# VectorE's loop returns at another place, and GpSimd's scatters and residual copies move into the closing part

## The chip, the cores and the metric

The kernel runs on one core of one Trainium2 chip. The metric is the device time of one execution in microseconds (us), lower is better. Five engines of the core work side by side: TensorE (PE, its weight loads PEld), VectorE (DVE), ScalarE (ACT), GpSimd (POOL) and SyncE (SP); each runs its own list of instructions in order, and they wait for one another on semaphores.

## The reference, cut to what matters

A tower over 64 images of 145 tokens of 128 numbers: patches are embedded, then four blocks follow, each a normalization, a layer and a residual sum.

```python
h = embed(x); h = concat(cls_tok, h)                # 64 x 145 x 128
h = h + attn0(layernorm(h))                         # h1: weights adapted by one gradient step per image
h = h + trig_ffn(layernorm(h))                      # h2: cos and sin of x / wavelength from a table of 1024, silu
h = h + attn1(layernorm(h))                         # h3: one causal head, softmax, then a norm
h = h + moe(layernorm(h))                           # output, with:
def moe(x):
    t = norm(x + attention(x) @ Wo + bo)            # 8 heads of 16
    p = softmax(t @ gate_W + gate_b)                # 8 experts, the best one is taken
    e, gw = argmax(p), max(p)
    return gw * (gelu(t @ W1[e] + b1[e]) @ W2[e] + b2[e])
```

## The kernel before, in words

The images go through in 16 chunks (CHUNKS) of four images, 580 tokens, held as 5 tiles of 116 tokens. The work on a chunk is cut into stages, and one body(i) of the program runs stages of four chunks at once: the embedding of chunk i+2 (pack on GpSimd, embed on TensorE), the front of chunk i+1 (embed_out, first attention, h1), the trig layer of chunk i, the back of chunk i-1 (second attention, h3, the eight heads) and the routing of chunk i-2. Bodies go from -1 to 17. The last ones also compute the experts' tiles; the change does not touch that.

A body has 32 ticks and a closing part. The ticks are an order written out by hand: functions such as back(tick, c) and route(tick, c) hold what an engine does in which tick, and each engine runs through the ticks on its own. Waits between engines are need(engine, semaphore, steps, name, chunk): wait until the named step of the chunk is done.

What VectorE does: the trig layer takes 16 groups g of angles; trig_steps (L857, four instructions) and trig_wrap (L865, L867) make one. Groups 4 to 15 are spread over the ticks from tick 1 on; groups 0 to 3 of the next chunk are made at the end, after tick 31. embed_out in tick 2 (L805, L808) takes the embedding out of PSUM; tick 3 masks the causal scores (L874, L876); tick 14 adds up h1 (L839); ticks 23 to 30 each take a row maximum of the eight heads' scores (L924), one after another with TensorE's scores for it. Then comes the closing part. TensorE and ScalarE compute the softmax and its product with the values, image by image. softmax_end waits for the result, takes the reciprocal of the sums (L937) and multiplies (L939); y4_stats adds the output projection (L960) and normalizes; norm_out makes x3; t_out (L975) writes the router's tokens t into the buffer rows.

What GpSimd does: it packs the image patches (L589; images 0 and 1 in ticks 4 and 7, images 2 and 3 at the end of the body, after TensorE's embeddings of images 0 and 1 have made room), computes the two small steps of each norm (L562, L565), the beta addition (L609, tick 0), h1 plus bias (L574, tick 8), the output bias (L618, tick 15), h2 (L603) and the hold of h1 (L598). Two things more concern the buffer rows, of 258 numbers a token: 128 of t, 128 of the residual h3, the gate's weight and the token's number. In tick 15 route issues five indirect DMAs (L636), one a tile, that scatter the rows of chunk i-2 to the expert's place in DRAM (expert_rows). In tick 20 back waits until these have landed (need_routed) and copies h3 of chunk i-1 into rows (L624). VectorE's t_out of chunk i-1 is ordered behind that, as it waits for a step of GpSimd that comes later.

SyncE loads the images with 24 DMAs a chunk (L434); each load of an image waits for the pack that frees its buffer. In the tail it waits for scatters to have landed (chunks 0 to 13, later all).

Each engine runs bodies -1 to 2 written out and then a loop. VectorE's is at L1155, `with dve.Fori(3, CHUNKS - 1) as i: body(i)`: 12 iterations, bodies 3 to 14, and so 11 returns. The return stands behind t_out and in front of the next body's tick 0. TensorE's loop turns in the middle of a body, at tick 14 (TURN_TICK).

Of the kernel before, what the change touches and what calls it, by code (L numbers as in the profile page):

```python
# [38 lines left out]
D = 128  # L39
IMGS = 4  # L40
CHUNKS = B // IMGS
# [3 lines left out]
NT = T // TT  # L45
# [4 lines left out]
E, FF = 8, 512  # L50
# [26 lines left out]
PADS_AT = 16  # L77
RUN_TICK = 9
SCATTER_TICK = 15
TURN_TICK = 14  # L80
PLACED = 4 + E - 1 + 11 + 3
NOWHERE = 16384
# [49 lines left out]
def need(engine, sem, steps, name, chunk):  # L132

    v = value(steps, name, chunk)
    if not isinstance(v, int) or v > 0:
        engine.wait_ge(sem, v)


def vit_tower(nc, x, cls_tok, tok_W, tok_b, tok_cls, tok_pos, W_phi, b_phi, W_e, b_e, W_g, g_bias, W_psi, b_psi,
# [3 lines left out]
    with ExitStack() as ctx:  # L143
# [264 lines left out]
        def need_routed(eng, c):  # L408

            if not isinstance(c, int) or c > 0:  # L410
                eng.wait_ge(routed, 80 * c)

        def take_waits(engine, waited):

            engine.sem_inc(waited, 1)
# [109 lines left out]
        def _(pool):  # L525
# [80 lines left out]
            def back(tick, c):  # L606
                if tick == 0:
                    need(pool, n_dve, NORM_DVE, "x3", c)
                    nc.gpsimd.tensor_tensor(hb3_tok[:, :, :], h2_tok[:, :, :],  # L609
                                            beta_row[0:TT].unsqueeze(1).to_broadcast([TT, NT, D]),  # L610
                                            ALU.add).then_inc(n_pool, 1)
                if tick == 11:
                    ln(b_dve, BACK_DVE, "y", EPS, c, b_pool, BACK_POOL)
                if tick == 13:
                    ln(b_dve, BACK_DVE, "4", EPS, c, b_pool, BACK_POOL)
                if tick == 15:
                    need(pool, b_pe, BACK_PE, "x4T", c)
                    nc.gpsimd.tensor_tensor(x4b_tok[:, :, :], x4_tok[:, :, :],  # L618
                                            bo_row[0:TT].unsqueeze(1).to_broadcast([TT, NT, D]),
                                            ALU.add).then_inc(b_pool, 1)  # L620
                if tick == 20:
                    need_routed(pool, c)
                    take_waits(pool, pool_waited)
                    nc.gpsimd.tensor_copy(rows[:, :, D:2 * D], h3_tok[:, :, :]).then_inc(b_pool, 1)  # L624

            def route(tick, c, at):
                if tick == at:
                    need(pool, r_dve, ROUTE_DVE, "run", c)
                    take_waits(pool, pool_waited)
                    need(pool, b_pool, BACK_POOL, "h3copy", c)  # L630
                    take_waits(pool, pool_waited)
                    if isinstance(c, int) and c == CHUNKS - 1:
                        pool.wait_ge(padded, 16 * E * PADS)
                        take_waits(pool, pool_waited)
                    for t in range(NT):
                        nc.gpsimd.indirect_dma_start(  # L636
                            out=expert_rows, out_offset=bass.IndirectOffsetOnAxis(ap=row_index[:, t:t + 1], axis=0),
                            in_=rows[:, t], in_offset=None).then_inc(routed, 16)

            def store_tile(k):  # L640

# [19 lines left out]
            def body(i, embeds=True, fronts=True, trigs=True, backs=True, routes=True, steps={}, end_steps={}):  # L661
                for tick in range(TICKS):
                    for m in range(2):
                        if embeds and tick == 4 + 3 * m:
                            pack(m, i + 2)
                    if backs:
                        back(tick, i - 1)
                    if routes:
                        route(tick, i - 2, SCATTER_TICK if backs else RUN_TICK)
                    if fronts:  # L670
                        front(tick, i + 1)
                    for k in steps.get(tick, ()):
                        step(k)
                if trigs:
                    trig_end(i)
                    ln(n_dve, NORM_DVE, "3", EPS, i, n_pool, NORM_POOL)
                if fronts:
                    hold(i + 1)
                if embeds:
                    pack(2, i + 2)  # L680
                    pack(3, i + 2)
                if backs:
                    ln(r_dve, ROUTE_DVE, "5", EPS, i - 1, r_pool, ROUTE_POOL)
                for k in end_steps.values():
                    step(k)
# [17 lines left out]
        def _(dve):  # L703
# [244 lines left out]
            def norm_stats(c):  # L948
                need(dve, t_pool, TRIG_POOL, "h2", c)
                stats(h2_tok, "3", c, n_dve, NORM_DVE)  # L950
# [158 lines left out]
                if k >= 2:  # L1109
                    tile_end(k - 2)  # L1110

            def body(i, fronts=True, trigs=True, backs=True, routes=True, steps={}, end_steps={}, places=None):
                for tick in range(TICKS):
                    if fronts and tick == 2:
                        embed_out(i + 1)
                    if routes:
                        route(tick, i - 2)
                    if backs:
                        back(tick, i - 1)
                    if fronts:  # L1120
                        front(tick, i + 1)
                    for g in range(KB, NI):
                        if trigs and tick == STEP_TICKS[g - KB]:
                            trig_steps(i, g)
                        if trigs and tick == STEP_TICKS[g - KB] + 1:
                            trig_wrap(i, g)
                    if places and tick == places[0]:
                        placing(*places[1:])
                    for k in steps.get(tick, ()):
                        step(k)  # L1130
                for g in range(KB):
                    if fronts:
                        trig_steps(i + 1, g)
                        trig_wrap(i + 1, g)
                    if trigs and g == 0:
                        silu(i)
                    if trigs and g == 1:
                        norm_stats(i)
                if backs:
                    softmax_end(i - 1)  # L1140
                    if end_steps:
                        step(end_steps["o4"])
                    y4_stats(i - 1)
                    if end_steps:
                        step(end_steps["onT"])
                if trigs:
                    norm_out(i)
                if backs:
                    t_out(i - 1)

            body(-1, trigs=False, backs=False, routes=False)
            body(0, backs=False, routes=False)
            body(1, routes=False)
            body(2)
            with dve.Fori(3, CHUNKS - 1) as i:  # L1155
                body(i)
            body(CHUNKS - 1, fronts=False, places=(TICKS - 1, 0, EARLY, CHUNKS - 3))
            body(CHUNKS, fronts=False, trigs=False, steps={t: (k,) for t, k in STEPS_IN_TICKS.items()},
                 end_steps=STEPS_IN_END)
# [658 lines left out]
```

## Time and profile before

| what | value |
|---|---|
| median of 3 runs | 2899.67 us (2898.93 to 2900.01) |
| the profiled execution | 2909.45 us |
| its span, first to last instruction | 2907.7 us |
| TensorE busy | 2131.7 us, 73% |
| VectorE busy | 2069.7 us, 71% |
| ScalarE busy | 1662.3 us, 57% |
| GpSimd busy | 678.8 us, 23% |

Durations come from the one profiled execution. "Busy" does not count waits, register operations and branches, so neither a wait nor a stop of an engine's list of instructions shows in it. A busy share is an average over stages; which engine another one waits for is read from the waits and from the order in time. A row of a timeline has start, length, engine, line, operation, output<-inputs with their shapes, the count, and in brackets the idle time before it and what ended it. "issue" stands where no releaser is seen.

### The profile page before, as it was taken

The page shows a single profiled execution, that of the slowest core. Times are in us where ns is not written, and L with a number is a line of the kernel's source. Part 1 is how long each engine was busy: PE and PEld are TensorE (multiplying, and loading weights), DVE is VectorE, ACT ScalarE, POOL GpSimd, SP SyncE. Part 2 cuts the span into 40 slices and gives each one's busy share as a digit, 9 for nine tenths or more (in the row PEclk, how much of TensorE's full clock was granted, in tenths as well). Part 3 has the DMA queues.
Part 4 walks back from the last instruction along what each step waited for, and adds up shares of the span by engine and source line. Part 5 has one row for each costly group of instructions (what it writes and reads, how often), then busy time and mean ns, then how long its engine had stood idle before and what let it go on. Part 6 is the DMA issues. An engine that isn't in the chain of part 4 may idle for free.

```text
span 2907.7 us, 55581 instructions
## 1 busy us (share of the span) xinstructions
PE 2131.7 (73%) x20869; PEld 1388.7 (48%) x20869; DVE 2069.7 (71%) x4277; ACT 1662.3 (57%) x1512; POOL 678.8 (23%) x563
## 2 busy tenths in 40 slices
PE   3567787877777777778777777777787867677678
PEld 3434353545454544535354545444353634356467
DVE  1588878786968688796869696877879796833233
ACT  0276666665747565666657575656666666733233
POOL 1212122222223121222222222212122120214034
PEclk6687878787888787887878788878788886878589
DMA  8414030403131120403040312103030000057455
GB/s 101 55 23 49 1 50 10 50 10 40 19 38 22 18 33 9 50 10 49 10 49 10 38 22 32 27 10 42 10 50 10 1 9 1 13 137 168 101 149 149
DMA packets 166503, 121.82 MB, mean 42 GB/s; under 512 B 40343, under 2 KB 157015, under 8 KB 166224
## 3 DMA queue, kind: packets, MB, share of 16 engines
q1 hardware_dynamic: 127632, 91.57, 21.1%
q0 software_dynamic: 14336, 14.46, 1.9%
q10 hardware_dynamic: 24256, 12.00, 1.6%
q8 instruction: 185, 3.03, 0.5%
q14 instruction: 94, 0.77, 0.1%
HBM read 95.64 MB, written 23.02 MB: 41 GB/s over the span
## 4 chain that ended last, share of the span: by engine, by line
PE 35%; DVE 33%; issue 15%; ACT 6%; POOL 5%; DMA 2%; SPq 1%; DVEq 1%; ACTq 1%; POOLq 0%
DVE kbuf L857 10%; PE psum L1603 5%; PE psum L1619 5%; DVE m L924 5%; DVE kbuf L865 4%; PE psum L1494 4%; POOL rstd L565 3%; ACT trig_buf L1289 3%; PE psum L1449 3%; PE psum L1429 2%; DVE bn L785 2%; PE psum L1585 2%; DVE x_room L798 2%; PE psum L1414 2%; DMA out_dram<-trig_buf,tail_ids 2%
## 5 line engine op out<-in xcount | busy, mean ns | idle before, releaser
L1222 ACT ACTIVATE trig_buf<-kbuf 128x2320 f32<-128x2320 int16 x512 | 1067.9, 2135 | 68.7 <-PE psum L1494 57.0
L1494 PE MATMUL psum<-trig_buf,trig_w 128*32 128x290 f32 x8192 | 697.5, 469 | 84.5 <-ACT trig_buf L1222 84.0
L857 DVE TENSOR_SCALAR kbuf<-x2T,lut_s,lut_b 128x580 int16<-128x580 f32 x1024 | 577.4, 627 | 86.9 <-issue 71.1
L1494 PEld LDWEIGHTS psum<-trig_buf,trig_w 128*32 128x32 f32 x8192 | 237.2, 120 | 393.4 <-ACT trig_buf L1222 160.7
L867 DVE TENSOR_SCALAR kbuf<-kbuf 128x4640 int16<-128x4640 int16 x256 | 355.9, 1390 | 8.8
L924 DVE TENSOR_REDUCE m<-psum 73x8 f32<-73x1160 f32 (+1 forms) x128 | 173.9, 1359 | 77.7 <-PE psum L1585 77.4
L1289 ACT ACTIVATE trig_buf<-psum 73x1160 f32<-73x1160 f32 (+1 forms) x128 | 145.0, 1133 | 146.0 <-PE psum L1603 146.0
L1603 PE MATMUL psum<-qk_room 32*73 32x145 f32 (+1 forms) x2048 | 145.7, 423 | 112.4 <-ACT trig_buf L1289 104.9
L589 POOL COPY packed_room<-patch_room 96x1144 f32<-96x1144 f32 x64 | 140.0, 2189 | 319.4 <-PE psum L1429 247.5
L865 DVE TENSOR_SCALAR kbuf<-kbuf 128x2320 int16<-128x2320 int16 x256 | 209.0, 816 | 4.6
L1429 PE MATMUL psum<-packed_room,patch_w_room 96*128 96x143 f32 x1024 | 159.8, 319 | 46.4 <-POOL packed_room L589 38.8
L562 POOL TENSOR_SCALAR ve<-mv 116x5 f32<-116x5 f32 x80 | 29.7, 371 | 675.6 <-DVE mv L790 675.6
L1429 PEld LDWEIGHTS psum<-packed_room,patch_w_room 96*128 96x128 f32 x1024 | 154.5, 222 | 48.4 <-POOL packed_room L589 40.1
L1603 PEld LDWEIGHTS psum<-qk_room 32*73 32x73 f32 (+1 forms) x2048 | 94.1, 207 | 164.2 <-ACT trig_buf L1289 127.2
L603 POOL TENSOR_TENSOR h_tok<-h_hold_room,h_tok 116x640 f32<-116x640 f32 x16 | 27.6, 1723 | 579.8 <-DVE h_tok L945 579.8
L1619 PE MATMUL psum<-trig_buf,v 73*32 73x145 f32 (+1 forms) x2048 | 138.3, 448 | 20.8 <-ACT trig_buf L1289 20.8
L1590 PE MATMUL psum<-ident,m 73*128 73x73 f32 (+1 forms) x128 | 38.8, 303 | 136.0 <-DVE m L924 135.8
L565 POOL TENSOR_TENSOR rstd<-ve,minus_half 116x5 f32<-116x5 f32 x80 | 134.9, 1686 | 6.7
L636 POOL DMA_INDIRECT expert_rows<-rows,row_index x80 | 117.7, 1472 | 39.4 <-issue 38.6
L937 DVE RECIPROCAL r<-psum 116x40 f32<-116x40 f32 x16 | 6.5, 408 | 168.7 <-PE psum L1705 168.7
L646 POOL DMA_INDIRECT out_dram<-trig_buf,tail_ids x88 | 86.7, 985 | 151.6 <-DVE trig_buf L1100 132.6
L1590 PEld LDWEIGHTS psum<-ident,m 73*128 73x128 f32 (+1 forms) x128 | 19.0, 148 | 209.1 <-DVE m L924 209.1
(335 smaller groups left out, 3503.0 us busy)
## 6 DMA issues: line engine op xcount, KB each, us to landing
patch_room<-in_x_dram SPq DMA_DIRECT2D x192, 143.0 KB, 4.7
patch_room<-in_x_dram SPq DMA_DIRECT2D x192, 142.3 KB, 6.4
expert_rows<-pad_rows SPq DMA_DIRECT2D x58, 129.0 KB, 7.8
patch_room<-in_L_ffn_W_dram SPq DMA_DIRECT2D x14, 256.0 KB, 3.6
trig_w<-in_L_ffn_W_dram SPq DMA_DIRECT2D x13, 256.0 KB, 3.4
patch_room<-expert_rows SPq DMA_DIRECT2D x12, 258.0 KB, 4.0
trig_w<-expert_rows SPq DMA_DIRECT2D x11, 258.0 KB, 4.5
patch_room<-in_L_ffn_W_dram ACTq DMA_DIRECT2D x10, 256.0 KB, 4.4
```

The source lines that it names most:

```text
L565: nc.gpsimd.tensor_tensor(rstd[name][:, :], ve[name][:, :], minus_half[:, :], ALU.pow).then_inc(sem_out, 1)
L589: nc.gpsimd.tensor_copy(packed[:, m % 2].rearrange("p k (w h) -> p k w h", w=PW), patches[:, m % 2].rearrange("p w (h k t) -> p k w h t", ...
L857: i = v.tensor_scalar(kbuf[:, b, 1, j], x2T[:, :], lut_s[:, n:n + 1], lut_b[:, n:n + 1], ALU.mult, ALU.add)
L865: v.tensor_scalar(kbuf[:, b, 0], kbuf[:, b, 1], float(LUT // 4), None, ALU.add).then_inc(t_dve, 1)
L867: v.tensor_scalar(kbuf[:, b], kbuf[:, b], LUT - 1, None, ALU.bitwise_and).then_inc(t_dve, 1)
L924: v.tensor_reduce(m4[0:n, r % 2, :].rearrange("p (j e) -> p j e", j=NJ)[:, :, HD:HD + 2], bk[0:n, :, 0:2 * N].rearrange("p j (g k) -> p j ...
L1222: a.activation(trig_buf[:, g % 2, cs], kbuf[:, g % KB, cs], ACT.Sin, bias=MINUS_PI, scale=FROM_LUT).then_inc(t_act, 1)
L1289: a.activation(p4[i % 2][0:n, t].rearrange("p j g k -> p j (g k)"), bk[0:n, :, 0:2 * N], ACT.Exp, scale=float(HD) ** -0.5).then_inc(b_act, 1)
L1429: i = mm(fr[:, m // 2, NPATCH * (m % 2):NPATCH * (m % 2) + NPATCH], patch_w[:, k], packed[:, m % 2, k], start=(k == 0), stop=(k == PS // 2 ...
L1494: i = mm(acc_ps[32 * j:32 * j + 32, half, 0:HALF], trig_w[:, at:at + 32], trig_buf[:, g % 2, cs, j, HALF * half:HALF * half + HALF], start ...
L1603: k = mm(bk[0:n, j, N * g:N * g + N], k4T[rows_j, g, at + k0:at + k0 + n], q4T[rows_j, g, at:at + N], start=True, stop=True)
L1619: last = mm(acc_ps[32 * j:32 * j + 32, i % 2, N * g:N * g + N], v4[0:n, t, i, NJ * g + j], p4[i % 2][0:n, t, j, g], start=(t == 0), stop=( ...
```

## The change

On VectorE, body(i) is cut in two functions: ticks(i), the 32 ticks and the four prepared groups behind them, and closing(i), from softmax_end to t_out. The loop now runs closing(i) and then ticks(i + 1), so that its return stands in front of softmax_end. The order of VectorE's work stays as it was. The ticks of body 3 stand ahead of the loop and the closing part of body 14 behind it; the loop has 11 iterations.

On GpSimd, the scatters of chunk i-2 and the copy of h3 of chunk i-1 move, in all bodies that have a front (2 to 14 for the scatters, 1 to 14 for the copy), from ticks 15 and 20 to the closing part, behind the hold of h1 and ahead of the packs of images 2 and 3. The copy still waits until the scatters have landed, now those issued just before it. In the bodies 15 to 17 they stay in their ticks.

```diff
-            def route(tick, c, at):
-                if tick == at:
-                    need(pool, r_dve, ROUTE_DVE, "run", c)
...
+            def residual(c):
+
+                need_routed(pool, c)
+                take_waits(pool, pool_waited)
+                need(pool, b_dve, BACK_DVE, "h3", c)
+                take_waits(pool, pool_waited)
+                nc.gpsimd.tensor_copy(rows[:, :, D:2 * D], h3_tok[:, :, :]).then_inc(b_pool, 1)
+
+            def scatter(c):
+
+                need(pool, r_dve, ROUTE_DVE, "run", c)
...
+                for t in range(NT):
+                    nc.gpsimd.indirect_dma_start(
+                        out=expert_rows, out_offset=bass.IndirectOffsetOnAxis(ap=row_index[:, t:t + 1], axis=0),
+                        in_=rows[:, t], in_offset=None).then_inc(routed, 16)
...
-                    if routes:
-                        route(tick, i - 2, SCATTER_TICK if backs else RUN_TICK)
+                    if routes and not fronts and tick == (SCATTER_TICK if backs else RUN_TICK):
+                        scatter(i - 2)
+                    if backs and not fronts and tick == RESIDUAL_TICK:
+                        residual(i - 1)
...
                 if fronts:
                     hold(i + 1)
+                    if routes:
+                        scatter(i - 2)
+                    if backs:
+                        residual(i - 1)
                 if embeds:
                     pack(2, i + 2)
                     pack(3, i + 2)
...
-            with dve.Fori(3, CHUNKS - 1) as i:
-                body(i)
+            ticks(3)
+            with dve.Fori(3, CHUNKS - 2) as i:
+                closing(i)
+                ticks(i + 1)
+            closing(CHUNKS - 2)
```

## Rows read from the trace of the kernel before

**Rows 1.** The page's chain that ended last, shares of the span by engine.
```profile
PE 35%; DVE 33%; issue 15%; ACT 6%; POOL 5%; DMA 2%; SPq 1%; DVEq 1%; ACTq 1%; POOLq 0%
```

**Rows 2.** Waits: engine, line waited for: us in total, times, longest us.
```profile
DVE r L937 <- PE psum L1705: 168.7, 16, 27.6
...
PE psum L1590 <- DVE m L924: 135.8, 110, 5.6
...
DVE kbuf L857 <- issue: 71.1, 10, 8.3
...
PE psum L1414 <- DVE s L876: 59.6, 12, 6.8
```

**Rows 3.** The loop's line L1155: count, duration ns min/median/max, first and last start us.
```profile
L1155 DVEq FUSED_REGOPS  x12: 62/63/63, 544.1 to 2282.9; - x12
...
L1155 DVEq COMPARE_BRANCH  x12: 55/63/63, 696.4 to 2428.4; - x12
```

**Rows 4.** Chain in time (start us, us, what) around two returns.
```profile
1805.44 0.06 DVEq L1155
...
1815.81 0.06 DVEq L1155
...
2279.92 0.06 DVEq L1155
```

**Rows 5.** Stretches: start:end length, busy PE PEld DVE ACT POOL, clock, DMA share, GB/s.
```profile
1805.44:1815.81 10.37, 9.96 (x105) 5.87 (x93) 2.17 (x9) 8.19 (x8) 4.79 (x2) 1.00 1.18 129
2279.92:2282.90 2.98, 2.60 (x34) 1.22 (x23) 2.17 (x9) 1.31 (x3) 2.04 (x1) 1.00 0.01 3
1783.45:1793.65 10.20, 8.34 (x100) 6.06 (x96) 1.31 (x1) 3.10 (x4) 0.00 (x0) 0.50 0.00 0
1719.71:1732.30 12.59, 8.83 (x94) 4.44 (x97) 12.45 (x20) 11.28 (x9) 7.44 (x5) 0.87 0.21 49
```

**Rows 6.** Busy time by stretch, L975 to L839: two without return, ten with.
```profile
394.57:453.34 58.77, 46.55 (x413) 29.69 (x414) 54.21 (x127) 41.70 (x40) 14.53 (x10) 0.85 0.38 47
544.68:603.54 58.86, 46.50 (x413) 29.69 (x414) 54.21 (x126) 41.69 (x40) 14.52 (x10) 0.86 0.42 48
...
sum 651.47, PE 476.36 PEld 304.59 DVE 513.28 ACT 418.32 POOL 143.29; mean PE 47.64 PEld 30.46 DVE 51.33 ACT 41.83 POOL 14.33
```

**Rows 7.** Timeline, VectorE and TensorE in two closing parts.
```profile
1783.39 1.37 DVE L867 TENSOR_SCALAR kbuf<-kbuf 128x4640 int16<-128x4640 int16 x1
1793.65 0.41 DVE L937 RECIPROCAL r<-psum 116x40 f32<-116x40 f32 x1 [8.90 <-PE psum L1705]
...
1636.62 0.82 DVE L939 TENSOR_TENSOR y_tok<-psum,r 116x640 f32<-116x640 f32 x1
...
1638.30 0.66 PE L1414 MATMUL psum<-ident,y_tok 116*128 116x116 f32 x5
```

**Rows 8.** Timeline of GpSimd in body 10; all scatters' landing; waits ahead of scatters.
```profile
1719.71 1.39 POOL L636 DMA_INDIRECT expert_rows<-rows,row_index  x1 [0.21 <-issue]
...
1726.98 1.39 POOL L636 DMA_INDIRECT expert_rows<-rows,row_index  x1 [0.31 <-issue]
1732.30 0.72 POOL L624 COPY rows<-h_tok 116x640 f32<-116x640 f32 x1 [3.93 <-DMA expert_rows<-rows,row_index]
...
1777.86 0.71 POOL L598 COPY h_hold_room<-h_tok_room 116x640 f32<-116x640 f32 x1
1797.54 2.15 POOL L589 COPY packed_room<-patch_room 96x1144 f32<-96x1144 f32 x1 [18.98 <-PE psum L1429]
...
DMA to landing us min/median/max: 4.0/4.6/10.0
...
POOL expert_rows L636 <- issue: 38.6, 77, 4.1
```

**Rows 9.** Busy time by stretch, L839 to the first L924: body 1, bodies 2 to 14.
```profile
304.87:332.04 27.17, 20.14 (x201) 9.72 (x193) 25.56 (x47) 23.19 (x16) 4.97 (x4) 0.92 0.01 2
...
sum 372.08, PE 267.80 PEld 129.01 DVE 351.87 ACT 329.12 POOL 165.33; mean PE 20.60 PEld 9.92 DVE 27.07 ACT 25.32 POOL 12.72
```

More of the change, by code:

```diff
@@ L79 @@
 SCATTER_TICK = 15
+RESIDUAL_TICK = 20
 TURN_TICK = 14
@@ L620, in back @@
                                             ALU.add).then_inc(b_pool, 1)
-                if tick == 20:
-                    need_routed(pool, c)
-                    take_waits(pool, pool_waited)
-                    nc.gpsimd.tensor_copy(rows[:, :, D:2 * D], h3_tok[:, :, :]).then_inc(b_pool, 1)
-            def route(tick, c, at):
-                if tick == at:
-                    need(pool, r_dve, ROUTE_DVE, "run", c)
[L629 to L638, printed above, removed]
+            def residual(c):
[6 more added lines that the diff above has]
+                need(pool, r_dve, ROUTE_DVE, "run", c)
+                take_waits(pool, pool_waited)
+                need(pool, b_pool, BACK_POOL, "h3copy", c)
+                take_waits(pool, pool_waited)
+                if isinstance(c, int) and c == CHUNKS - 1:
+                    pool.wait_ge(padded, 16 * E * PADS)
+                    take_waits(pool, pool_waited)
+                for t in range(NT):
+                    nc.gpsimd.indirect_dma_start(
+                        out=expert_rows, out_offset=bass.IndirectOffsetOnAxis(ap=row_index[:, t:t + 1], axis=0),
+                        in_=rows[:, t], in_offset=None).then_inc(routed, 16)
             def store_tile(k):
@@ L1110, in step, with ticks @@
                     tile_end(k - 2)
-            def body(i, fronts=True, trigs=True, backs=True, routes=True, steps={}, end_steps={}, places=None):
+            def ticks(i, fronts=True, trigs=True, backs=True, routes=True, steps={}, places=None):
                 for tick in range(TICKS):
@@ L1138, in body, with closing @@
                         norm_stats(i)
+            def closing(i, trigs=True, backs=True, end_steps={}):
                 if backs:
@@ L1149, in body @@
                     t_out(i - 1)
+            def body(i, fronts=True, trigs=True, backs=True, routes=True, steps={}, end_steps={}, places=None):
+                ticks(i, fronts, trigs, backs, routes, steps, places)
+                closing(i, trigs, backs, end_steps)
             body(-1, trigs=False, backs=False, routes=False)
```

## The prediction

> **What bounds the kernel now.** I read the chain that ended last first: TensorE holds 35% of it, VectorE 33% and "issue" 15% [rows 1]. So VectorE is on the path for long stretches, and something that is no instruction is on it as well. The list of waits says where a part of that is: 71.1 us before VectorE's L857, in 10 pieces, with no releaser [rows 2]. Ten pieces of about 7 us are one per turn of a loop. The line of VectorE's loop, L1155, has 12 branches, of which 11 go back; between them the register operation that opens an iteration [rows 3]. In the chain by time the branch after body 10 stands at 1805.44 and that operation at 1815.81 [rows 4]: 10.37 us, of which the body's last arithmetic covers 2.17 us [rows 5], so some 8.2 us show as idle.
>
> Why so long is seen at the eleventh return. Its branch stands at 2279.92 [rows 4], the operation behind it at 2282.9 [rows 3]: 2.98 us. In the first case the 16 DMA engines were full (share 1.18, 129 GB/s: the image loads that packs 2 and 3 release), in the second empty (0.01) [rows 5]. So the return needs something that comes through the DMA engines, and queues behind the image loads; alone it costs 3 us.
>
> **Part 1, the return moved in front of the division.** The loop now ends after the ticks and their four prepared steps, before softmax_end waits for TensorE. The ticks of body 3 come in front of the loop and the closing part of body 14 behind it, so 10 returns remain, after the ticks of bodies 4 to 13.
>
> What goes at the old place: I don't take the 8.3 us whole, because other work is late next there. The kernel has the counterexample in itself: bodies 1 to 3 are written out, so the turns 1 to 2 and 2 to 3 have no return, with the same loads running (DMA share 0.38 and 0.42). From t_out (L975) to the h1 addition in tick 14 (L839) these take 58.77 and 58.86 us, the ten turns with a long return 651.47 in sum, 65.15 each [rows 6]. Gain 65.15 - 58.82 = 6.33 us a turn, 63 us for ten. What eats the other 2 us is in the same rows: VectorE is busy 54.2 us instead of 51.3 in a turn without return, since its first steps then fall beside GpSimd's beta addition and first pack. That is late next, and after it TensorE with v3b. The bounds: TensorE's own idle before it turns the router's tokens, put down to VectorE, is 59.6 us [rows 2] (that alone would be gained if nothing else moved), the 71.1 us are the upper end. The eleventh, short return I price at nothing: of its 2.98 us the body's last arithmetic covers 2.17 [rows 5].
>
> What it costs at the new place: the last prepared step ends with L867, 1783.39 to 1784.76; its wait is over when L867 starts, so the branch can go at 1783.45. The division's reciprocal starts at 1793.65, released by TensorE, after 8.90 us of idle [rows 7]; that idle is there in all 16 closings (168.7 us in sum [rows 2]). The stretch 1783.45 to 1793.65 has a DMA share of 0.00 [rows 5]. With 2.98 us the return is done at 1786.4, 7 us ahead. With 10.37 us it would be 1793.8, and a little later with part 2 (below). Behind the reciprocal there is a second cover: TensorE embeds an image before it turns the normalized rows; in the closing before this one VectorE has them at 1636.62 + 0.82 = 1637.44, and TensorE comes to them at 1638.30 [rows 7], 0.9 us later. Cost: nothing; at worst 10.37 us and part 2's stretching, 1783.45 + 10.37 + 1.45 - 1793.65 = 1.6 us, so 0.7 us past that cover or, without it, 1.6: 7 to 16 us in ten closings.
>
> **Part 2, scatters and copy moved on GpSimd.** Per body five scatters of 1.39 us (1719.71 to 1728.37, 8.66 us), 3.93 us for their landing, a copy of 0.72 us [rows 8]: 13.3 us, that is 12.6 until the copy starts. Nothing on GpSimd waits behind them in the ticks: h2 comes much later. But VectorE runs its angle steps beside them, and is stretched. From L839 to the first row maximum (L924) it needs 372.08 us in the 13 bodies 2 to 14, 28.62 each, 27.07 of it busy, and in body 1, which scatters nothing, 27.17, 25.56 of it busy [rows 9]: the same 47 instructions, 1.5 us longer. TensorE waits for that maximum, up to 5.6 us [rows 2], so the 1.45 us are on the path: 13 x 1.45 = 19 us. Body 1 still has the copy there (0.72 us), so I set the upper end at 0.3 us more a body, 23 us; the lower end is 0, should TensorE's part of the ticks 23 to 30 set the end.
>
> In the closing the same 13.3 us come behind the hold (1777.86 + 0.71 = 1778.57) and in front of pack 2, which waits for TensorE's first embedding until 1797.54 after 18.98 us of idle [rows 8]: done at 1778.57 + 13.3 = 1791.9, 5.7 us ahead. What queues behind them is pack 2, pack 3 and the last norm's pair; who waits for these is TensorE's last two embeddings and t_out. VectorE's prepared steps 2 and 3 are then stretched by the 1.45 us instead: L867 ends near 1786.2, still ahead of the reciprocal by 4 us with a return of 3 us. SyncE waits for the scatters only in the tail, for chunks up to 13, whose scatter stays in tick 15 of body 15, as all that follows it.
>
> The scatters run at 1.39 us each beside VectorE's steps [rows 8], so both get on, slowed. The Trainium skill (SBUF — State Buffer, Who interferes with whom) says otherwise: VectorE in its two-port modes and GpSimd lock each other out for a whole instruction, which speaks against scatters beside the last steps. If they got nothing done until VectorE rests, see rival B.
>
> **Sum.** The profiled execution took 2909.45 us (2907.7 us span and 1.75 us around it), less 63 and 19: 2827.5. The median of the runs shown is 9.8 us lower, 2899.67; I take the same saving from it: 2818 us. If profiling lengthens the loads, a return outside it may be a little cheaper than I priced.
>
> **Rivals.**
> A. The return stays expensive in its new place, as the scatters now write to DRAM just then (their stretch shows a DMA share of 0.21 and 49 GB/s [rows 5]). For it: it queues behind transfers. Against: 0.21 is far nearer to 0.01 than to 1.18. With 10.37 us: 8 to 16 us lost, 2826 to 2834.
> B. The scatters don't get on before VectorE's last step ends at 1784.76. Then 1784.76 + 13.3 = 1798.1, pack 2 is 0.6 us late in 13 closings: 8 us, 2826. Against: the 1.39 us of rows 8.
> C. The gap comes back a few instructions later, at a piece of VectorE's code that is needed in ticks 0 to 5 while the loads run. Then only part 2 is left: 2899.67 - 19 = 2881. For it: the gap at the old place was nothing else. Against: the written out turns of rows 6 run straight on under the same loads without one.
> D. Slower: GpSimd stands in the closing at the copy, until the scatters have landed, with both packs behind it. The landing took 10.0 us at most [rows 8]; if that were the rule in the closing, on top of B, and the longest gap ahead of a scatter, 4.1 us, came with it [rows 8], pack 2 would start at 1784.76 + 8.66 + 4.1 + 10.0 + 0.72 = 1808.2, 10.7 us late: 13 x 10.7 = 139 us against 82 gained, 2957. It decides from 82 / 13 = 6.3 us of lateness a body. Against: the median landing is 4.6 us, and the DMA engines are idle in the closing.
>
> **How the numbers follow.** Forecast 0.70, A 0.08, B 0.10, C 0.07, D 0.04, and 0.01 for no difference (both parts hidden elsewhere). The forecast's own terms go from 2899.67 - 71 - 23 = 2806 to 2899.67 - 60 - 0 = 2840. A and B end at 2834 with my middle terms, and at 2899.67 - 60 - 10 + 16 = 2846 with a loss of 3 us on the first and half of the second. C and D lie outside. So 2804 to 2846, with 2 us for the timing itself at the lower end. About 0.2% is what this kernel's timing can tell from no change; forecast, A, B and C are all faster by more: 0.95, within 0.2%: 0.01, slower: 0.04.
>
> **What would show it.** Right: no idle put down to "issue" in front of L857; L975 to L839 near 59 us; branch to register operation near 3 us in the closing, and the reciprocal still released by TensorE; L839 to L924 near 27 us; pack 2 still released by TensorE. Wrong: idle before the reciprocal without a releaser (A), pack 2 released by GpSimd's own copy or by the scatters (B, D), an "issue" gap in ticks 0 to 5 (C).

## The result and the profile after

The kernel after takes 2810.41 us (median of 3 runs, 2809.03 to 2810.74) against 2899.67 us: a ratio of 0.9691, with a 95% interval of 0.9669 to 0.9713. That is 89.3 us less, where 82 were forecast, and 2810.4 lies inside the range of 2804 to 2846. The profiled execution took 2810.41 us (a span of 2808.7), so it stands on its median; that of before stood 9.8 us above its own, so the two traces differ by more, 99.0 us of span.

The page of the kernel after: the busy time by engine, and the chain that ended last.

```profile
PE 2120.8 (76%) x20869; PEld 1380.1 (49%) x20869; DVE 2085.0 (74%) x4277; ACT 1660.7 (59%) x1512; POOL 683.9 (24%) x563
...
PE 38%; DVE 35%; issue 11%; ACT 7%; POOL 5%; DMA 2%; SPq 1%; ACTq 1%; DVEq 0%; POOLq 0%
```

VectorE is busy 15 us longer than before, and the kernel is 89 us shorter: nothing was saved in arithmetic. In the chain "issue" falls from 15% [rows 1] to 11%.

The waits after (engine, line waited for, releaser: us in total, times, longest us). Line numbers have moved: L857 is now L868, L937 is L948, L589 is L590, L636 is L641, L624 is L629.

```profile
DVE r L948 <- PE psum L1725: 161.6, 16, 27.6
...
POOL packed_room L590 <- PE psum L1449: 71.1, 28, 15.0
...
POOL rows L629 <- DMA expert_rows<-rows,row_index: 49.9, 14, 3.9
POOL expert_rows L641 <- issue: 39.8, 77, 5.2
```

The 71.1 us of "issue" ahead of the first angle steps [rows 2] have no successor in this list. The reciprocal is still released by TensorE in all 16 closings. GpSimd waits for TensorE ahead of 28 packs, the residual copy waits 3.9 us at most for the scatters to land, and the longest pause ahead of a scatter is 5.2 us.

The loop's line in one closing: the branch that goes back and the register operation that opens the next iteration (count, ns, first and last start).

```profile
L1173 DVEq COMPARE_BRANCH  x1: 63/63/63, 1719.7 to 1719.7; - x1
...
L1173 DVEq FUSED_REGOPS  x1: 74/74/74, 1722.6 to 1722.6; - x1
```

The timeline of that closing, first GpSimd, then VectorE (start, length, engine, line; in brackets the idle time before it).

```profile
1713.64 0.71 POOL L599 COPY h_hold_room<-h_tok_room 116x640 f32<-116x640 f32 x1
1714.57 2.23 POOL L641 DMA_INDIRECT expert_rows<-rows,row_index  x1 [0.22 <-issue]
...
1727.41 0.72 POOL L629 COPY rows<-h_tok 116x640 f32<-116x640 f32 x1 [3.48 <-DMA expert_rows<-rows,row_index]
1732.29 2.15 POOL L590 COPY packed_room<-patch_room 96x1144 f32<-96x1144 f32 x1 [4.16 <-PE psum L1449]
1741.13 2.64 POOL L610 TENSOR_TENSOR h_tok<-h_tok,beta_row 116x640 f32<-116x640 f32 x1 [1.06 <-DVE x_tok L809]
1744.04 2.16 POOL L590 COPY packed_room<-patch_room 96x1144 f32<-96x1144 f32 x1 [0.27 <-issue]
...
1716.29 2.46 DVE L868 TENSOR_SCALAR kbuf<-x2T,lut_s,lut_b 128x580 int16<-128x580 f32 x4
...
1719.63 1.60 DVE L878 TENSOR_SCALAR kbuf<-kbuf 128x4640 int16<-128x4640 int16 x1
1729.49 0.41 DVE L948 RECIPROCAL r<-psum 116x40 f32<-116x40 f32 x1 [8.26 <-PE psum L1725]
...
1742.29 5.21 DVE L868 TENSOR_SCALAR kbuf<-x2T,lut_s,lut_b 128x580 int16<-128x580 f32 x4
```

The branch goes at 1719.7 and the next iteration opens at 1722.6, 2.9 us later (2.8 to 3.3 us at all ten returns); the reciprocal comes at 1729.49, 6.9 us after that, and TensorE releases it. On GpSimd the hold ends at 1714.35, scatters, landing and copy at 1728.13, and pack 2 starts 4.16 us later, released by TensorE.

This margin is 3.04 to 4.67 us in nine of the twelve closings that have scatters and a pack 2. In the other three a pause ahead of a scatter ate most or all of it: pack 2 starts 1.26, 0.37 and 0.11 us behind the copy, the last time with no releaser seen, behind a pause of 5.22 us:

```profile
2032.88 2.14 POOL L590 COPY packed_room<-patch_room 96x1144 f32<-96x1144 f32 x1
```

It was not late even there (2.61 us behind the reciprocal of 2030.27; 2.60 in the closing of 828.80), but nothing was left.

Where the time went is read from stretches that are bounded by the same instructions in both kernels. Stretches after: the return above, then the sums of ten turns from t_out to the h1 addition, of the 13 stretches from h1 to the first row maximum, of ten from the reciprocal to the output projection (y4; one of them ahead of its sum), and of ten bodies from h1 to h1 (length, busy PE PEld DVE ACT POOL, clock, DMA share, GB/s).

```profile
1719.70:1722.60 2.90, 2.90 (x51) 2.18 (x48) 1.53 (x1) 1.55 (x2) 2.36 (x2) 0.50 0.27 68
...
sum 592.13, PE 458.81 PEld 295.39 DVE 543.62 ACT 416.87 POOL 144.66; mean PE 45.88 PEld 29.54 DVE 54.36 ACT 41.69 POOL 14.47
...
sum 348.17, PE 273.83 PEld 132.44 DVE 327.91 ACT 304.90 POOL 56.12; mean PE 21.06 PEld 10.19 DVE 25.22 ACT 23.45 POOL 4.32
...
828.80:834.93 6.13, 6.13 (x50) 6.13 (x50) 1.23 (x2) 3.13 (x4) 3.20 (x2) 0.93 0.05 7
...
sum 62.66, PE 62.66 PEld 62.66 DVE 12.32 ACT 31.39 POOL 34.18; mean PE 6.27 PEld 6.27 DVE 1.23 ACT 3.14 POOL 3.42
...
sum 1502.82, PE 1177.15 PEld 738.72 DVE 1248.49 ACT 984.50 POOL 373.65; mean PE 117.72 PEld 73.87 DVE 124.85 ACT 98.45 POOL 37.37
```

The last two of these stretches in the kernel before, in the same order.

```profile
sum 68.16, PE 68.16 PEld 68.13 DVE 12.33 ACT 31.27 POOL 31.97; mean PE 6.82 PEld 6.81 DVE 1.23 ACT 3.13 POOL 3.20
...
sum 1583.52, PE 1184.46 PEld 745.41 DVE 1230.85 ACT 986.31 POOL 369.44; mean PE 118.45 PEld 74.54 DVE 123.09 ACT 98.63 POOL 36.94
```

Ten turns take 592.13 us instead of 651.47 [rows 6], 59.3 less. The 13 stretches from h1 to the first maximum take 348.17 instead of 372.08 [rows 9], 23.9 less. From the reciprocal to y4 ten closings take 62.66 instead of 68.16, 5.5 less, which no step of the prediction held; between the last maximum and the reciprocal they take 2.1 more. Together 86.6 us, each read from one profiled execution of either kernel. Between the h1 addition of body 1 and the end of body 14 the traces differ by 86.4 (304.87 to 2429.21 before, 300.24 to 2338.16 after), so these four account for the loop. The other 12.6 us of span lie in the start (4.6) and the tail (8.0) and were not followed; the 9.8 us by which the profiled execution of before stood above its median may be among them.

### The profile page after: what moved, and what is told of

It is laid out like the page before. It is cut to its first block, busy times and chain, and to the rows that moved or that the text cites. A ratio compares the mean times of both kernels' runs of the same rounds, so it can differ in the third digit from the quotient of the medians.

```text
span 2808.7 us, 55496 instructions
## 1 busy us (share of the span) xinstructions
PE 2120.8 (76%) x20869; PEld 1380.1 (49%) x20869; DVE 2085.0 (74%) x4277; ACT 1660.7 (59%) x1512; POOL 683.9 (24%) x563
## 4 chain that ended last, share of the span: by engine, by line
PE 38%; DVE 35%; issue 11%; ACT 7%; POOL 5%; DMA 2%; SPq 1%; ACTq 1%; DVEq 0%; POOLq 0%
DVE kbuf L868 10%; PE psum L1623 5%; DVE m L935 5%; PE psum L1639 5%; PE psum L1514 4%; DVE kbuf L876 3%; ACT trig_buf L1309 3%; POOL rstd L566 3%; PE psum L1449 2%; PE psum L1469 2%; PE psum L1605 2%; DVE kbuf L878 2%; DVE bn L796 2%; PE psum L1687 2%; DVE x_room L809 2%
## 5 line engine op out<-in xcount | busy, mean ns | idle before, releaser
L1514 PE MATMUL psum<-trig_buf,trig_w 128*32 128x290 f32 x8192 | 704.7, 472 | 93.6 <-ACT trig_buf L1242 92.6
L868 DVE TENSOR_SCALAR kbuf<-x2T,lut_s,lut_b 128x580 int16<-128x580 f32 x1024 | 600.3, 648 | 6.9 <-ACT x2T L1205 6.9
L878 DVE TENSOR_SCALAR kbuf<-kbuf 128x4640 int16<-128x4640 int16 x256 | 356.0, 1391 | 8.8
L876 DVE TENSOR_SCALAR kbuf<-kbuf 128x2320 int16<-128x2320 int16 x256 | 202.2, 790 | 4.6
L590 POOL COPY packed_room<-patch_room 96x1144 f32<-96x1144 f32 x64 | 140.9, 2202 | 137.8 <-PE psum L1449 71.1
L641 POOL DMA_INDIRECT expert_rows<-rows,row_index x80 | 124.8, 1560 | 40.6 <-issue 39.8
L948 DVE RECIPROCAL r<-psum 116x40 f32<-116x40 f32 x16 | 6.5, 407 | 161.6 <-PE psum L1725 161.6
L651 POOL DMA_INDIRECT out_dram<-trig_buf,tail_ids x88 | 86.6, 984 | 145.4 <-DVE trig_buf L1111 126.4
L1639 PEld LDWEIGHTS psum<-trig_buf,v 73*32 73x32 f32 (+1 forms) x2048 | 88.1, 166 | 62.3 <-ACT trig_buf L1309 27.9
```

Source lines behind the costliest of these rows:

```text
L590: nc.gpsimd.tensor_copy(packed[:, m % 2].rearrange("p k (w h) -> p k w h", w=PW), patches[:, m % 2].rearrange("p w (h k t) -> p k w h t", ...
L868: i = v.tensor_scalar(kbuf[:, b, 1, j], x2T[:, :], lut_s[:, n:n + 1], lut_b[:, n:n + 1], ALU.mult, ALU.add)
L876: v.tensor_scalar(kbuf[:, b, 0], kbuf[:, b, 1], float(LUT // 4), None, ALU.add).then_inc(t_dve, 1)
L878: v.tensor_scalar(kbuf[:, b], kbuf[:, b], LUT - 1, None, ALU.bitwise_and).then_inc(t_dve, 1)
L1514: i = mm(acc_ps[32 * j:32 * j + 32, half, 0:HALF], trig_w[:, at:at + 32], trig_buf[:, g % 2, cs, j, HALF * half:HALF * half + HALF], start ...
L1639: last = mm(acc_ps[32 * j:32 * j + 32, i % 2, N * g:N * g + N], v4[0:n, t, i, NJ * g + j], p4[i % 2][0:n, t, j, g], start=(t == 0), stop=( ...
```

## The experiments

Three other readings would fit the same result: the gain comes from the division's wait as a cover and not from leaving the loads (e8 asks that); the gap is VectorE's own and not the loads' (e3, e5); the two parts lean on each other (e1, e2). The edits are cut: that of e3 is against the kernel before, that of e8 against e1, the others against the kernel after. Line numbers move by a few from run to run.

### e1: the return alone

GpSimd as before, VectorE as after.

```diff
+                    if routes:
+                        route(tick, i - 2, SCATTER_TICK if backs else RUN_TICK)
...
-                    if routes:
-                        scatter(i - 2)
-                    if backs:
-                        residual(i - 1)
```

> VectorE's half of the change alone; GpSimd scatters and copies in ticks 15 and 20 as before. If the two halves are independent and the return is worth 5.95 us at each of ten turns (65.15 to 59.2 us from t_out to the h1 addition, as the changed kernel's trace shows): 2899.7 - 60 = 2840 us, no gap without a releaser ahead of the first angle step, and 28.6 us from h1 to the first row maximum as before. If the halves need each other (scatters in the ticks eat what the return gives), well above 2850.

Measured: 2855.62 us beside 2899.05 of before, ratio 0.9846 (0.982 to 0.9872). 43.4 us less, so the 2840 us of two independent halves did not come. The other case, scatters in the ticks that eat the return's gain, is not what the stretches show either. Stretches: ten turns; TensorE's first and second embedding in one closing; ten stretches from reciprocal to y4; ten bodies.

```profile
sum 596.46, PE 454.11 PEld 294.93 DVE 543.29 ACT 416.86 POOL 144.71; mean PE 45.41 PEld 29.49 DVE 54.33 ACT 41.69 POOL 14.47
...
990.26:994.26 4.00, 4.00 (x19) 3.99 (x19) 1.23 (x2) 0.00 (x0) 0.00 (x0) 0.52 0.02 4
994.60:996.73 2.13, 2.13 (x20) 2.13 (x19) 0.00 (x0) 1.91 (x3) 1.99 (x1) 1.00 0.00 0
...
sum 74.22, PE 74.22 PEld 74.17 DVE 12.31 ACT 32.54 POOL 32.04; mean PE 7.42 PEld 7.42 DVE 1.23 ACT 3.25 POOL 3.20
...
sum 1535.36, PE 1165.70 PEld 741.64 DVE 1260.48 ACT 984.27 POOL 371.18; mean PE 116.57 PEld 74.16 DVE 126.05 ACT 98.43 POOL 37.12
```

The ten turns gain 55.0 us of the forecast 63. But the ten stretches from the reciprocal to y4 grow from 68.16 to 74.22. TensorE is busy in all of them, and what differs is its granted clock: in this closing the first embedding runs almost wholly at the lower level of 1.2 GHz (4.00 us at 0.52), while the second, of as many matmuls, takes 2.13 us at 1.00, the 2.4 GHz level. In the kernel after, the first embedding takes less; a closing of the same loop in its timeline of TensorE:

```profile
828.56 2.68 PE L1449 MATMUL psum<-packed_room,patch_w_room 96*128 96x143 f32 x16
```

Its stretch from the reciprocal is that of 828.80 in the rows of the kernel after, at a clock of 0.93. The kernel before has both kinds, in two closings that follow one another:

```profile
1001.48:1009.03 7.55, 7.55 (x50) 7.54 (x50) 1.23 (x2) 3.13 (x4) 3.20 (x2) 0.75 0.04 9
1161.76:1167.72 5.96, 5.96 (x50) 5.96 (x50) 1.23 (x2) 3.12 (x4) 3.19 (x2) 0.95 0.04 7
```

Over all ten, the clock is 0.75 to 0.95 in the kernel before, 0.61 to 0.85 in e1 and 0.89 to 0.93 in the kernel after. So a part of the return's gain is given back by the same matmuls at the lower clock, in a stretch that neither part touches. What TensorE does just ahead doesn't tell the closings apart: in the 20 us ahead of each of these four reciprocals (828.80, 990.51 in e1, 1001.48, 1161.76) it is busy 15.64 us at a clock of 0.50. Why the clock rises earlier in some closings stays open.

### e2: GpSimd alone

GpSimd as after, VectorE's loop as before.

```diff
-            ticks(3)
-            with dve.Fori(3, CHUNKS - 2) as i:
-                closing(i)
-                ticks(i + 1)
-            closing(CHUNKS - 2)
+            with dve.Fori(3, CHUNKS - 1) as i:
+                body(i)
```

> GpSimd's half alone; VectorE's loop returns behind t_out as before. Independent halves: 13 bodies x 1.84 us = 24 us, 2876 us, with 26.8 us from h1 to the first row maximum and the ten 8 us gaps still there. If the closing part pays for the scatters (pack 2 late), 2883 or more, and the wait of pack 2 ends on GpSimd's own work.

Measured: 2879.55 us, ratio 0.9937 (0.9921 to 0.9954). 19.5 us less, between the two cases that were expected (2876, and 2883 or more), and near the prediction's 19, but only as a sum of steps up and down. The wait at the old return:

```profile
DVE kbuf L868 <- issue: 80.1, 11, 8.5
```

Stretches: the 13 from h1 to the first maximum, then ten bodies.

```profile
sum 348.19, PE 259.81 PEld 127.83 DVE 328.02 ACT 307.22 POOL 56.07; mean PE 19.99 PEld 9.83 DVE 25.23 ACT 23.63 POOL 4.31
...
sum 1569.59, PE 1191.27 PEld 749.93 DVE 1218.58 ACT 986.60 POOL 371.93; mean PE 119.13 PEld 74.99 DVE 121.86 ACT 98.66 POOL 37.19
```

The scatters' stage gains the same 23.9 us as in the kernel after, return or no return: that term is independent of the other part, and pack 2 is not late. The long gap is where it was. Ten bodies win 13.9 us here and 48.2 in e1, 62.1 together, and 80.7 in the kernel after. The missing 18.6 lie in stretches with the same work, above all in ten turns (53.0 together, 59.3 in the kernel after) and from the reciprocal to y4 (3.1 us more together, 5.5 less in the kernel after). What decides at which instruction the clock rises was not tried, so why the two help each other stays open.

### e8: the return in tick 14

e1 with the return in a place where VectorE has no wait to hide it, but no image is loading.

```diff
-            ticks(3)
+            ticks(3, end=TURN_TICK)
             with dve.Fori(3, CHUNKS - 2) as i:
+                ticks(i, first=TURN_TICK)
                 closing(i)
-                ticks(i + 1)
+                ticks(i + 1, end=TURN_TICK)
+            ticks(CHUNKS - 2, first=TURN_TICK)
             closing(CHUNKS - 2)
```

> As the run with VectorE's half alone, but the loop returns in front of tick 14, where VectorE has work without a pause and no image is being loaded. Theory Q (the return is dear because it queues behind the image loads; alone it costs 3 us): a branch to the register operation of 3 us, of which work already issued covers up to 2: 1 to 3 us a return, ten to eleven returns, 2850 to 2872 us. Theory H (the return costs about 10 us anywhere, and the gain comes from hiding it behind the wait for the division): the 8 us show at tick 14, 2890 to 2905 us.

Measured: 2851.77 us, ratio 0.9838 (0.9821 to 0.9854), beside 2855.62 of e1. One return of it (the loop's line):

```profile
L1162 DVEq COMPARE_BRANCH  x1: 62/62/62, 1673.2 to 1673.2; - x1
...
L1162 DVEq FUSED_REGOPS  x1: 74/74/74, 1676.1 to 1676.1; - x1
```

The arithmetic around it in the timeline, and all such idle time in the waits:

```profile
1674.14 2.05 DVE L857 TENSOR_SCALAR kbuf<-x2T,lut_s,lut_b 128x580 int16<-128x580 f32 x4
1676.38 0.82 DVE L839 TENSOR_TENSOR h_tok_room<-psum,h_tok_room 116x640 f32<-116x640 f32 x1 [0.18 <-issue]
```

```profile
DVE h_tok_room L839 <- issue: 1.9, 7, 0.4
```

Again 2.9 us from branch to register operation; the steps that were already handed to VectorE fill it but for 0.18 us here and 1.9 us in the whole run. The ten returns take 2.8 to 3.1 us, at a DMA share of 0.04 or less. So the wait for the division is not needed: a return that stands beside no image load is nearly free, as the work that VectorE already has covers it.

### e3: the old place, without the loads

The kernel before, with the image loads of chunks 2 to 15 left out on SyncE, and GpSimd's waits for them.

```diff
-            body(0)
-            body(1)
-            with sp.Fori(2, CHUNKS - 2) as i:
-                body(i)
...
-                pool.wait_ge(x_loaded[m % 2], 96 * (2 * c + m // 2 + 1))
-                take_waits(pool, pool_waited)
+                if isinstance(c, int) and c < 2:
+                    pool.wait_ge(x_loaded[m % 2], 96 * (2 * c + m // 2 + 1))
+                    take_waits(pool, pool_waited)
```

> The kernel before, without the loads of the images of chunks 2 to 15 (the packs then copy what the buffers hold from chunk 1, so the output is another). The return stays behind t_out. Q: branch to register operation 3 us at all eleven returns instead of 10.4, t_out to h1 near 58 us, 2830 to 2842 us. H: the 8 us gaps stay, within 10 us of 2900.

Measured: 2839.67 us, ratio 0.9799 (0.9777 to 0.9821). A return at the old place (the loop's line), and the wait behind it:

```profile
L1152 DVEq COMPARE_BRANCH  x1: 63/63/63, 1762.2 to 1762.2; - x1
...
L1152 DVEq FUSED_REGOPS  x1: 63/63/63, 1765.3 to 1765.3; - x1
```

```profile
DVE kbuf L854 <- issue: 8.9, 11, 1.0
```

3.1 us instead of 10.37 [rows 4], and 8.9 us of idle in 11 gaps instead of 71.1 in ten [rows 2]. VectorE's instructions and its loop are those of before; only the loads, and GpSimd's waits for them, are gone. The ten turns take 592.73 us, as in the kernel after (592.13), and 2839.67 us lies within the 2830 to 2842 of theory Q.

### e5: the loads moved to the new return

The kernel after, with packs 0 and 1 out of ticks 4 and 7 and into the closing, ahead of the scatters, so that they release image loads just where the return now stands.

```diff
-                        if embeds and tick == 4 + 3 * m:
-                            pack(m, i + 2)
...
                     hold(i + 1)
+                    if embeds:
+                        pack(0, i + 2)
+                        pack(1, i + 2)
                     if routes:
                         scatter(i - 2)
```

> The changed kernel with packs 0 and 1 moved from ticks 4 and 7 to the closing part, between the hold and the scatters, so that the loads of images 2 and 3 run while VectorE's loop returns. Theory Q: the return is dear again, 8 to 10 us from branch to register operation, and since VectorE's last steps are stretched by the two packs as well, the reciprocal stands 3 to 6 us late, idle without a releaser ahead of it; the turns get 3.4 us shorter (as in the turn to body 14, 55.8 us, which has no packs). Net about 0 to +30 us, 2805 to 2840 us. Theory H (a wait of 8 us hides any return): only the shorter turns show, 2770 us.

Measured: 2856.97 us, ratio 0.9858 (0.9826 to 0.9889) to before at 2898.38, so 46.6 us worse than the kernel after and above every case that was expected. One return as a stretch; the wait ahead of the reciprocal; the reciprocal, the residual copy and packs 2 and 3 in the timeline.

```profile
1756.00:1765.10 9.10, 7.24 (x65) 6.05 (x58) 1.50 (x1) 1.55 (x2) 4.86 (x4) 0.56 1.18 143
```

```profile
DVE r L950 <- issue: 69.8, 9, 8.4
```

```profile
1765.19 0.41 DVE L950 RECIPROCAL r<-psum 116x40 f32<-116x40 f32 x1 [7.69 <-issue]
...
1768.92 0.71 POOL L629 COPY rows<-h_tok 116x640 f32<-116x640 f32 x1 [7.15 <-DMA expert_rows<-rows,row_index]
1769.59 4.27 POOL L590 COPY packed_room<-patch_room 96x1144 f32<-96x1144 f32 x2
```

The return takes 9.10 us at a DMA share of 1.18, and nine reciprocals start behind it with no releaser: what rival A forecast, here by the loads. The copy waits 7.15 us for the landing instead of 3.48: the mechanism of rival D. Between the last maximum and the reciprocal ten closings take 338.39 us instead of 314.56, 23.8 more, while the turns win 11.2 and the stretches from the reciprocal to y4 6.0. The ten bodies lose 23.1 (1525.96 against 1502.82), and the 16.3 us that remain are lost between y4 and t_out. They come unevenly, 0 to 4.8 us a body. Packs 2 and 3 stand ahead of the last norm's pair on GpSimd; they start 4.40 us behind the reciprocal here (1769.59 - 1765.19) and 2.80 in the kernel after (1732.29 - 1729.49), and so fall beside VectorE's step y_tok<-y_tok,mv,g_row (1.40 us in the kernel after, L977), which takes 2.13 us in this closing and 5.60 in another. My expectation had the reciprocal late and 3.4 us less a turn; the turns won 1.1 each, and it left out the lateness behind y4 and that the start is longer as well (body 1's h1 ends the start at 315.69 instead of 300.24).

The return's price is settled by these three: 2.9 us in tick 14, 3.1 us in the old place without loads, 9.1 us in the new place with them. It follows the loads and not the place. What it waits for can be seen among the DMA queues. The queue lines of kind "instruction" for the return of rows 5 (1805.44 to 1815.81 before) and the one shown of the kernel after (1719.70 to 1722.60): packets, MB, share of 16 engines.

```profile
q14 instruction: 1, 0.01, 0.6%
...
q14 instruction: 1, 0.01, 1.2%
```

Each of the 42 returns in the traces of before, after, e8 and e3 has exactly one packet of this queue. In the first one here it moves between 1812.9 and 1813.0, 7.5 us after the branch, in the second between 1720.7 and 1720.8, 1.0 us after; the iteration opens 2.9 and 1.9 us later. So of the 7.5 us by which the first stop is longer, 6.5 lie ahead of that packet, while the loads fill the engines.

The Trainium skill (Runtime: NRT & Kernel Launch, Instruction fetch mechanics) says that a taken branch whose target is outside the engine's current two pages of instructions makes the engine fetch the target's page by DMA before it goes on. The traces agree: at each return of VectorE's long loop there is a stop and one packet of an instruction queue, and the stop is three times as long where the DMA engines are full.

### e4: the first two packs late

The turn still holds two packs and a beta addition beside VectorE's first steps: in the timeline after, L868 takes 5.21 us beside L610 and a pack; the same four instructions alone take 2.05 us (e8, ahead of tick 14). In e4 packs 0 and 1 wait for the fourth row maximum and stand in tick 27; from there VectorE has no angle steps left until the maxima are done.

```diff
-                        if embeds and tick == 4 + 3 * m:
-                            pack(m, i + 2)
+                    if embeds and tick == 27:
+                        if backs:
+                            need(pool, b_dve, BACK_DVE, "s4_3", i - 1)
+                            take_waits(pool, pool_waited)
+                        pack(0, i + 2)
+                        pack(1, i + 2)
```

> The changed kernel with packs 0 and 1 moved from ticks 4 and 7 behind the fourth row maximum (tick 26), where VectorE has only row maxima to take until the end of the ticks. If the 59.2 us of a turn hold 3.4 us of VectorE stretched by the two packs, as the turn to body 14 (55.8 us) says: 12 turns x 3.4 = 41 us, 2770 us; the return stays at 3 us, since the loads are over before it. If the difference of body 14 has another source (no loads at all there), 2800 to 2812.

Measured: 2770.82 us, ratio 0.9558 to before (0.9527 to 0.9589), 39.6 us better than the kernel after, as expected for packs that stretch VectorE, and the fastest of all beside e7. Sum of its ten turns:

```profile
sum 558.04, PE 452.75 PEld 292.09 DVE 503.04 ACT 415.71 POOL 101.36; mean PE 45.27 PEld 29.21 DVE 50.30 ACT 41.57 POOL 10.14
```

Timeline of GpSimd and VectorE in one body of e4:

```profile
1660.33 4.25 POOL L590 COPY packed_room<-patch_room 96x1144 f32<-96x1144 f32 x2 [31.49 <-DVE m L938]
...
1663.30 1.36 DVE L938 TENSOR_REDUCE m<-psum 72x8 f32<-72x1160 f32 x1 [1.06 <-PE psum L1608]
...
1713.84 3.29 DVE L871 TENSOR_SCALAR kbuf<-x2T,lut_s,lut_b 128x580 int16<-128x580 f32 x4
```

The packs take 4.25 us for two, and VectorE's maximum beside them keeps its 1.36 us and waits 1.06 us for TensorE. VectorE's first step after t_out (L871 here) takes 3.29 us beside the beta addition alone, where it took 5.21 with a pack as well. The ten turns are 34.1 us shorter than in the kernel after, with GpSimd's busy time in the turn at 10.14 us instead of 14.47 and VectorE's at 50.30 instead of 54.36: what the prediction named as late next once the return is gone is worth over half as much again (34.1 to 59.3). It is the packs and not their loads: e3, with the packs in their ticks and without loads, has turns of 59.3 us.

### e6 and e7: the output bias late as well

The same for GpSimd's output bias (tick 15, from h1 on beside VectorE's steps), in e6 on the kernel after and in e7 on e4.

```diff
-                if tick == 15:
+                late = not isinstance(c, int) or c < CHUNKS - 2
+                if tick == (26 if late else 15):
+                    if late:
+                        need(pool, b_dve, BACK_DVE, "s4_3", c)
+                        take_waits(pool, pool_waited)
```

> The changed kernel with GpSimd's output bias (1.55 us, tick 15) moved behind the fourth row maximum. The normalization beside it takes 2.6 us instead of 1.37; if that is on the path, 14 bodies x 1.2 = 17 us, 2793 us. If VectorE waits there for something else anyway, 2810.

> Packs 0 and 1 and the output bias, all behind the fourth row maximum: the sum of the two runs with one of them, 58 us if both hold, 2752 us; it stands above the sum by as much as TensorE and ScalarE take over.

Measured: e6 2808.98 us (ratio to before 0.9695, 0.9663 to 0.9726), 1.4 us from the kernel after, which tells nothing; e7 2770.76 us (0.9557, 0.9525 to 0.9588), no other than e4. The gain expected of e7 missed. For e6 the 2810 us came, but not for the reason given with it, that VectorE waits there for something else. Stretches of e6: the 13 from h1 to the first maximum, ten from the reciprocal to y4, ten bodies.

```profile
sum 332.35, PE 255.57 PEld 127.24 DVE 312.11 ACT 307.39 POOL 36.34; mean PE 19.66 PEld 9.79 DVE 24.01 ACT 23.65 POOL 2.80
...
sum 68.24, PE 68.24 PEld 68.24 DVE 12.32 ACT 31.36 POOL 34.14; mean PE 6.82 PEld 6.82 DVE 1.23 ACT 3.14 POOL 3.41
...
sum 1501.71, PE 1175.08 PEld 745.59 DVE 1236.42 ACT 984.05 POOL 373.75; mean PE 117.51 PEld 74.56 DVE 123.64 ACT 98.41 POOL 37.38
```

The local gain came: 348.17 to 332.35, 1.22 us in each of 13 bodies. But ten bodies take 1501.71 us instead of 1502.82. The ten stretches from the reciprocal to y4 take 5.6 us more, with TensorE busy in all of them, those from the last maximum to the reciprocal 2.3 more, the turns 2.7 more. So what VectorE wins ahead of the maxima is lost behind them, half of it where TensorE does the same work in more time.

## Why the prediction was right, step by step

**The stop and its cause.** Right. The 71.1 us were the return, and e3 shows that the loads make it long: without them it costs 3.1 us in the same place. The packet that the longer stop waits for is in the traces (e5).

**Part 1, the gain at the old place: 63 forecast, 59.3 measured.** The reading of rows 6 held: the turn takes 59.21 us, 0.4 above the 58.82 of the turns written out, and VectorE is busy 54.36 us in it, where these rows had 54.2. Alone (e1) the same move gave 55.0. Taking the whole gap of 8.2 us a turn instead would have given 82.

**Part 1, the cost at the new place: nothing.** Right in size: 2.9 us from branch to opening, 6.9 us ahead of the reciprocal. The scatters, which raise the DMA share there to 0.27, don't lengthen it (rival A did not come). The reason that I gave was only half of it: e8 has no wait at its return and loses 1.9 us in the whole run.

**Part 2: 19 forecast, 23.9 measured.** This is the term that was mis-sized. I priced 1.45 us from body 1, whose only difference is that it scatters nothing, and left the copy's share to the upper end. Body 1 before, with the copy and without scatters, took 27.17 us [rows 9]; with neither, the 13 bodies after take 26.78 in the mean (348.17 / 13). So the copy was worth 0.39 us, and body 1 alone says the same, 27.17 before and 26.78 after: 1.45 + 0.39 = 1.84 us, times 13 is 23.9, just above the upper end of 23.

**Part 2, the cost in the closing: nothing.** Right in time, with less to spare than I wrote. In the closing shown pack 2 starts 4.16 us after the copy, forecast 5.7; hold to copy's end takes 13.78 us, forecast 13.3. Rivals B and D cost nothing. But I took the pauses ahead of scatters only into rival D, and in one of twelve closings one of them, 5.22 us, used up the whole margin: that D stayed away there was luck. VectorE's prepared steps are stretched (L868 2.46 us, L878 1.60 instead of 1.37 [rows 7]), by half of what was forecast: the last ends 6.88 us behind GpSimd's hold, where it was 6.19 [rows 7 and 8], so 0.7 us for the forecast 1.45. The reciprocal is released by TensorE as before.

**What the sum left out.** From the reciprocal to y4 the closings became 5.5 us shorter and the stretch ahead of it 2.1 longer. I added the two parts as if each held by itself and nothing else moved. With both in, this came out within 5 us (86.6 against 82 in the loop), in part by luck, as the misses of the steps (-4, +5 and +3) partly cancel. For the return alone it would not have: e1, forecast by my own term, would have been 63 us better and was 43.4. The step that fails is the addition: TensorE's granted clock in the closing's first embedding is not the same from kernel to kernel, and the same 16 matmuls cost 2.7 to 4.0 us by that. What sets it was not found.

**Rival C** did not come: VectorE's first steps after t_out have no idle without a releaser.

## What to carry to other kernels

A loop return with idle time and no releaser behind it is priced at the place and not at the loop: look at the DMA share of the stretch from the branch to the register operation that opens the next iteration, and move the return to where no bulk loads run; a wait to hide it is welcome but not needed. For what is left at the old place use a turn of the same kernel that has no return, if there is one, and not the gap itself. And when GpSimd's copies are moved off VectorE's fast steps, look at what is late behind: the same move was worth 40 us in one stage (e4) and nothing in another (e6).

## What the runs showed of the hardware that was not expected

A gain can be given back by the clock alone. From the reciprocal to y4 ten closings take 5.6 us more in e6 than in the kernel after, and 6.1 more in e1 than in the kernel before, for the same instructions and with TensorE busy throughout; where the clock is 0.52 an embedding of 16 matmuls takes 4.00 us, at 1.00 2.13.

A loop's return shows among the DMA queues: one packet of an instruction queue in each of 42 returns, 1.0 us behind the branch where only scatters move (1719.7) and 7.5 us behind it where image loads fill the engines (1805.44).

GpSimd slows VectorE in two very different degrees. Beside the scatters L868 takes 2.46 us, beside a beta addition and a pack 5.21, beside a beta addition 3.29 (e4), alone 2.05 (e8). The scatters take 1.26 to 2.23 us each in that stretch. The Trainium skill (SBUF — State Buffer, Who interferes with whom) has one exclusive lock between the two engines, held for a whole instruction. The pack and the addition come near to it: they lie beside L868 for 3.64 us and lengthen it by 3.16. The scatters, if they hold it for the whole of their busy time, don't: they lie beside L868 for 1.90 us and lengthen it by 0.41.
